# An attention and convolution kernel: the order of the query units and the place where their weights are split

## The diff under test

Unit 1 is now the second half of the tokens for pair 0, and so uses kvqh and kvql; the units after it are (1,0), (2,0), (3,0), (1,1), (2,1), (3,1). The weights of pairs 1 to 3 are split pair by pair: GpSimd multiplies them by the scale in place, ScalarE copies the high part, GpSimd subtracts. Pair 1 goes ahead of the loop, pairs 2 and 3 in sub-units 0 and 1. VectorE's four low parts and ScalarE's four high parts of all pairs together are gone. The query weights are loaded into wo_raw instead of pf, the output weights follow into it in sub-unit 4, and GpSimd's split of the core weights goes from sub-units 0 and 1 to 2 and 3. In `head` three of the four query tiles of unit 1 stand ahead of the first maxima, and not one. The projection of the first tokens waits for one unit more.

```diff
--- before.py
+++ after.py
@@ -56,7 +56,10 @@
     FINISHED_LOW_AT = {(15, 0): 0, (15, 1): 1}
     CENTRE_AT, CENTRED_LOW_AT = {(14, 3): 0, (15, 1): 1}, {(15, 0): 0, (15, 2): 1}
     OUT_WEIGHTS_AT = {(2 * p + 6, 0): p for p in range(PAIRS)}
-    CORE_WEIGHTS_AT = {(0, 3): 0, (1, 1): 1, (1, 3): 2}
+    CORE_WEIGHTS_AT = {(2, 3): 0, (3, 0): 1, (3, 3): 2}
+    QUERY_WEIGHTS_SCALED_AT, QUERY_WEIGHTS_HIGH_AT, QUERY_WEIGHTS_LOW_AT = (
+        {(0, 2): 1, (1, 0): 2}, {(0, 3): 1, (1, 1): 2}, {(1, 0): 1, (1, 3): 2})
+    UNIT_ORDER = [(0, 0), (0, 1)] + [(p, 0) for p in range(1, PAIRS)] + [(p, 1) for p in range(1, PAIRS)]
     LAST_WEIGHTS_AT = (0, 1)
 
 
@@ -115,8 +118,7 @@
         sumt, rect = sb("sumt", [P, 2, QT]), sb("rect", [P, 2, QT])
 
 
-        wq_raw = pf[:].rearrange("p a b -> p (a b)")[:, 0:(PAIRS - 1) * C].rearrange(
-            "p (q t n) -> p q t n", q=PAIRS - 1, t=CT)
+        wq_raw = wo_raw[:, 0:PAIRS - 1, :].rearrange("p q (t n) -> p q t n", t=CT)
         kvq_raw = rbc[:].rearrange("p a b -> p (a b)").rearrange("p (t n) -> p t n", t=CT)
         last_raw = onorm[:]
         v_full, q_full = rbc[:, 0, :].rearrange("p (m n) -> p m n", n=KD), rbc[:, 1, :]
@@ -182,7 +184,7 @@
                 return next(b for b, t in enumerate(self.batches) if t.start <= c < t.stop)
 
         n1, n2 = Norm("n1", [(0, 2), (2, 4)]), Norm("n2", [(0, 1), (1, 2), (2, 3), (3, 4)])
-        wq_hi, wq_lo = sem("wq_hi"), sem("wq_lo")
+        wq_scaled, wq_hi, wq_lo = sem("wq_scaled"), sem("wq_hi"), sem("wq_lo")
         wo_hi, wo_lo = sem("wo_hi"), sem("wo_lo")
         core_hi, core_lo = sem("core_hi"), sem("core_lo")
         last_hi, last_lo = sem("last_hi"), sem("last_lo")
@@ -226,9 +228,9 @@
 
 
         FIRST_MAXIMA = 2 * QT
-        head = [("tile", 1, 0)] + [("max", 0, n) for n in range(3)] + [("tile", 1, 1), ("max", 0, 3), ("tile", 1, 2)]
-        head += [("max", 0, 4), ("max", 0, 5), ("tile", 1, 3), ("max", 0, 6), ("tile", 2, 0), ("max", 0, 7)]
-        head += [("turn values",)] + [("tile", 2, c) for c in range(1, CT)] + [("max", 1, 0), ("max", 1, 1)]
+        head = [("tile", 1, c) for c in range(CT - 1)] + [("max", 0, n) for n in range(3)] + [("tile", 1, CT - 1)]
+        head += [("max", 0, n) for n in range(3, 6)] + [("tile", 2, 0), ("max", 0, 6), ("max", 0, 7), ("tile", 2, 1)]
+        head += [("turn values",), ("tile", 2, 2), ("tile", 2, 3), ("max", 1, 0), ("max", 1, 1)]
 
         def max_tile(s, n):
 
@@ -268,7 +270,7 @@
             return wqh[:, pair - 1], wql[:, pair - 1]
 
         def unit_at(u):
-            return u % PAIRS, u // PAIRS
+            return UNIT_ORDER[u]
 
         def three_pass(pe, bank, hi_lo_pairs, first=True, final=True):
 
@@ -338,7 +340,6 @@
             sp.dma_start(wq_raw, query_w).then_inc(wq_loaded, 16)
             sp.dma_start(last_raw, last_w).then_inc(last_loaded, 16)
             sp.dma_start(core_raw[:].rearrange("p t n -> p (t n)"), core_w).then_inc(core_loaded, 16)
-            sp.dma_start(wo_raw[:], out_w).then_inc(wo_loaded, 16)
             sp.dma_start(first_raw[:], first_w).then_inc(first_loaded, 16)
             sp.dma_start(bias_col[:], bias_w).then_inc(bias_loaded, 16)
 
@@ -368,6 +369,10 @@
             spread_queries_high(1)
             spread_queries_low(1)
             for s in range(SUBS + 1):
+                if s == 4:
+
+                    sp.wait_ge(wq_lo, PAIRS - 1)
+                    sp.dma_start(wo_raw[:], out_w).then_inc(wo_loaded, 16)
                 if s == 2:
 
                     sp.wait_ge(st_made, 2 * STEPS)
@@ -446,6 +451,15 @@
                 pool.tensor_tensor(xl[:, c, half(1)], src, xh[:, c, half(1)].bitcast(F32), ALU.subtract
                                    ).then_inc(norm.low_pool, 1)
 
+            def query_weights_scaled(q):
+
+                pool.tensor_tensor(wq_raw[:, q], wq_raw[:, q], n1.rstd[:].rearrange("p (t n) -> p t n", n=1).to_broadcast(
+                    [P, CT, P]), ALU.mult).then_inc(wq_scaled, 1)
+
+            def query_weights_low(q):
+                pool.wait_ge(wq_hi, q + 1)
+                pool.tensor_tensor(wql[:, q], wq_raw[:, q], wqh[:, q].bitcast(F32), ALU.subtract).then_inc(wq_lo, 1)
+
             def centre_late(c):
 
                 pool.wait_ge(n2.mean_kept, c + 1)
@@ -483,10 +497,17 @@
             centre(n1, 3, centred)
             centred_low(n1, 3, centred)
 
+            pool.wait_ge(wq_loaded, 16)
+            pool.wait_ge(n1.rstd_done, len(n1.batches))
+            query_weights_scaled(0)
+
+            pool.wait_ge(wq_scaled, 1)
             pool.wait_ge(k_hi, 2)
             pool.wait_ge(kv_kept, 1)
             pool.tensor_tensor(ka[KD:P, half(1)], kv_full[0:KD, half(1)], ka[0:KD, half(1)].bitcast(F32),
                                ALU.subtract).then_inc(k_lo_pool, 1)
+            pool.wait_ge(k_lo_pool, 1)
+            query_weights_low(0)
 
             pool.wait_ge(q_hi, 1)
             pool.wait_ge(q_kept, 1)
@@ -513,10 +534,14 @@
                     pool.wait_ge(core_loaded, 16)
                     split(w2h[:, 3 * n:3 * n + 3], w2l[:, 3 * n:3 * n + 3], core_raw[:, 3 * n:3 * n + 3],
                           core_hi, core_lo, n + 1)
+                if step in QUERY_WEIGHTS_SCALED_AT:
+                    query_weights_scaled(QUERY_WEIGHTS_SCALED_AT[step])
+                if step in QUERY_WEIGHTS_LOW_AT:
+                    query_weights_low(QUERY_WEIGHTS_LOW_AT[step])
                 if step in OUT_WEIGHTS_AT:
                     p = OUT_WEIGHTS_AT[step]
 
-                    pool.wait_ge(ring_made, made["queries", PAIRS + p])
+                    pool.wait_ge(ring_made, made["queries", UNIT_ORDER.index((p, 1))])
                     pool.wait_ge(wo_loaded, 16)
                     split(*query_weights(p), wo_raw[:, p, :].rearrange("p (t n) -> p t n", t=CT), wo_hi, wo_lo, p + 1)
                 if step[1] == 1 and step[0] >= 2:
@@ -586,10 +611,10 @@
             first_weights_high(2)
             first_weights_high(3)
 
-            act.wait_ge(wq_loaded, 16)
-            for c in range(CT):
-                act.activation(wqh[:, :, c, :], wq_raw[:, :, c, :], ACT.Copy, scale=n1.rstd[:, c:c + 1]
-                               ).then_inc(wq_hi, 1)
+            def query_weights_high(q):
+                act.wait_ge(wq_scaled, q + 1)
+                hi(wqh[:, q], wq_raw[:, q], wq_hi)
+
             act.wait_ge(ring_made, made["queries", 0])
             first_queries_high(0, slice(0, KD))
             for j in range(HALVES):
@@ -597,6 +622,7 @@
                 hi(ka[0:KD, half(j)], kv_bank[j][0:KD, :], k_hi)
             act.wait_ge(n1.low_pool, CT)
             hi(kv_full[:, half(1)], kv_bank[1], kv_kept)
+            query_weights_high(0)
 
             act.wait_ge(k_lo, 1)
             hi(kv_full[:, half(0)], kv_bank[0], kv_kept)
@@ -625,9 +651,6 @@
                     if k == 2 and s >= 1:
                         keep_outputs(s - 1)
                     act.wait_ge(st_made, g + 1)
-                    if g == 0:
-
-                        act.wait_ge(wq_lo, CT)
                     if g >= 2:
                         act.wait_ge(low_dve, g - 1)
                         act.wait_ge(low_pool, g - 1)
@@ -636,6 +659,8 @@
                     if g >= 2:
                         act.wait_ge(av_made, g - 1)
                     act.activation(ph[:, g % 2, :], scores, ACT.Exp).then_inc(exp_hi, 1)
+                    if (s, k) in QUERY_WEIGHTS_HIGH_AT:
+                        query_weights_high(QUERY_WEIGHTS_HIGH_AT[s, k])
                     if (s, k) in QUERIES_AT:
                         queries_high(QUERIES_AT[s, k])
                     if (s >= 3 and s % 2 == 1 and k == 3 and s < SUBS - 1) or (s, k) == (SUBS - 1, 2):
@@ -737,6 +762,8 @@
 
             def queries(u):
                 ring_bank_free(("queries", u))
+                if u - 2 < PAIRS - 1:
+                    pe.wait_ge(wq_lo, u - 1)
                 for c in range(CT):
                     queries_tile(u, c)
 
@@ -860,8 +887,8 @@
             for kind, *item in head:
                 if kind == "tile":
                     u, c = item
-                    if u == 1:
-                        pe.wait_ge(wq_lo, c + 1)
+                    if u == 2 and c == 0:
+                        pe.wait_ge(wq_lo, 1)
                     queries_tile(u, c)
                 elif kind == "max":
                     s, n = item
@@ -925,7 +952,7 @@
                 if (s, k) in PROJECT_AT:
                     n = PROJECT_AT[s, k]
                     ring_bank_free(("project", n))
-                    pe.wait_ge(o_lo, PAIRS)
+                    pe.wait_ge(o_lo, PAIRS + 1)
                     pe.wait_ge(wo_lo, PAIRS)
                     project_out(n, ring_bank(("project", n)), range(PAIRS)).then_inc(ring_made, 1)
                 if (s, k) in PARTIAL_AT:
@@ -1149,11 +1176,6 @@
             first_weights_low(2)
             first_weights_low(3)
 
-            for c in range(CT):
```

(6 more changed lines are left out.)

## The computation

```python
def _L0_conv_ref(x, query_proj, key_proj, value_proj, out_proj):      # x: 8 x 512 x 32 x 32, 8 heads of 64
    rx = x.reshape(B, C, -1).transpose(0, 2, 1)                        # 1024 tokens of 512 channels
    q = jnp.einsum('bnd,hkd->bnhk', rx, query_proj)
    k = jnp.einsum('bmd,dk->bmk', rx, key_proj)                        # one key and one value for all heads
    attn = jax.nn.softmax(jnp.einsum('bnhk,bmk->bnhm', q, k), axis=-1)
    v = jnp.einsum('bmd,dv->bmv', rx, value_proj)
    o = jnp.einsum('bnhm,bmv->bnhv', attn, v)
    return jnp.einsum('bnhv,dhv->bnd', o, out_proj).reshape(s)
x = x + _L0_conv_ref(_gn(x), ...)      # _gn: group normalisation, 32 groups
x = x + _L1_conv_ref(_gn(x), ...)      # 3x3 convolution whose weight is a product of three factors
```

## The kernel as it stood

| what | value |
|---|---|
| time, median of 3 runs (lowest, highest) | 294.22 us (293.4, 322.41) |
| the profiled execution: time, span of its slowest core | 292.71 us, 290.9 us |
| spans of the 8 cores | 288.2 to 290.9 us |
| busy: PE, PE weight load, DVE, ACT, POOL | 280.0, 228.9, 212.8, 170.3, 155.4 us |
| chain that ended last, by engine | PE 87%, DVE 7%, DMA 3% |
| GpSimd low part of a step (L506), 64 times | mean 1330 ns |
| VectorE maximum (L1106), 120 times | mean 683 ns |
| wo_raw <- out_w, issued at the start | 1024 KB, 15.8 us to landing |

### Profiler output for the unedited kernel

How to read it: one execution, slowest core, us unless ns; L and a number is a source line. 1 busy time by engine, 2 the same in 40 slices (tenths; PEclk the granted TensorE clock), 3 DMA queues, 4 the chain that set the end, 5 groups by cost and what they waited for, 6 DMA issues and landing times.

```text
span 290.9 us, 3698 instructions; the slowest of 8 cores (288.2 to 290.9 us)
## 1 busy us (share of the span) xinstructions
PE 280.0 (96%) x1225; PEld 228.9 (79%) x1225; DVE 212.8 (73%) x345; ACT 170.3 (59%) x208; POOL 155.4 (53%) x136
## 2 busy tenths in 40 slices
PE   7799999999999999999999999999999999989994
PEld 5577877878888888888888878888888888767893
DVE  1887899898768868985995887578766959575053
ACT  1484576676857767776775767555544884124001
POOL 5394357776625575772866566284343798041001
PEclk9759999999999999999999999999999999999999
DMA  6990130022004005002310400220000000000034
GB/s 166 305 296 0 32 80 0 3 67 62 19 25 104 18 1 127 3 19 54 74 21 2 126 1 21 70 59 21 0 1 18 1 20 0 0 0 3 0 146 145
DMA packets 14371, 15.35 MB, mean 53 GB/s; under 512 B 7952, under 2 KB 8976, under 8 KB 14224
## 3 DMA queue, kind: packets, MB, share of 16 engines
q1 hardware_dynamic: 14080, 14.85, 19.3%
q10 hardware_dynamic: 272, 0.26, 0.3%
HBM read 7.41 MB, written 2.13 MB: 33 GB/s over the span
## 4 chain that ended last, share of the span: by engine, by line
PE 87%; DVE 7%; DMA 3%; issue 1%; ACT 1%; SPq 0%; DVEq 0%
PE ring L762 10%; PE st L773 10%; PE st L780 10%; PE ob L799 9%; PE ob L795 9%; PE ob L796 9%; PE ring L277 4%; PE ring L278 4%; PE ring L279 4%; DMA x<-x 2%; DVE pl L1031 2%; PE st L831 2%; DVE nmax L1106 1%; PE st L277 1%; PE st L1016 1%; PE st L278 1%
## 5 line engine op out<-in xcount | busy, mean ns | idle before, releaser
L506 POOL TENSOR_TENSOR pl<-pf,ph 128x512 fp32r<-128x512 f32 x64 | 84.9, 1330 | 71.4 <-ACT ph L638 69.3
L1106 DVE TENSOR_REDUCE nmax<-ring 128x1 f32<-128x512 f32 x120 | 80.0, 683 | 19.0 <-PE ring L762 17.6
L638 ACT ACTIVATE ph<-st 128x1024 fp32r<-128x1024 f32 x64 | 65.6, 1025 | 35.9 <-PE ob L799 35.9
L635 ACT ACTIVATE pf<-st 128x1024 f32<-128x1024 f32 x64 | 65.8, 1028 | 19.5 <-PE st L780 13.1
L1031 DVE TENSOR_TENSOR pl<-pf,ph 128x512 fp32r<-128x512 f32 x64 | 69.6, 1089 | 0.7 <-ACT ph L638 0.3
L773 PE MATMUL st<-qa,ka 128*128 128x512 f32 x128 | 51.0, 398 | 0.0
L780 PE MATMUL st<-qb,kb 65*128 65x512 f32 x128 | 50.9, 397 | 0.0
L799 PE MATMUL ob<-pl,v 128*128 128x512 f32 x128 | 50.4, 394 | 0.4 <-DVE pl L1031 0.4
L795 PE MATMUL ob<-ph,v 128*128 128x512 f32 x128 | 50.6, 395 | 0.0
L796 PE MATMUL ob<-ph,v 128*128 128x512 f32 x128 | 50.2, 392 | 0.0
L762 PE MATMUL ring<-ka,qa 128*128 128x512 f32 x120 | 48.8, 410 | 1.2 <-DVE nmax L1106 1.2
(11 more groups left out here) (198 smaller groups left out, 384.1 us busy)
## 6 DMA issues: line engine op xcount, KB each, us to landing
qa<-qs SPq DMA_DIRECT2D x28, 128.0 KB, 2.9
x<-x SPq DMA_DIRECT2D x4, 512.0 KB, 7.1
qb<-qs SPq DMA_DIRECT2D x14, 128.0 KB, 2.5
rbc<-bounce SPq DMA_DIRECT2D x14, 128.0 KB, 3.4
out<-x SPq DMA_DIRECT2D x7, 256.0 KB, 2.2
wo_raw<-out_w SPq DMA_DIRECT2D x1, 1024.0 KB, 15.8
pf<-query_w SPq DMA_DIRECT2D x1, 768.0 KB, 12.5
core_raw<-core_w SPq DMA_DIRECT2D x1, 576.0 KB, 13.7
```

The costliest lines, as they stand in the source:

```text
L506: pool.tensor_tensor(pl[:, g % 2, cols], pf[:, g % 2, cols], ph[:, g % 2, cols].bitcast(F32), ALU.subtract).then_inc(low_pool, 1)
L635: act.activation(pf[:, g % 2, :], scores, ACT.Exp).then_inc(exp_full, 1)
L638: act.activation(ph[:, g % 2, :], scores, ACT.Exp).then_inc(exp_hi, 1)
L1106: dve.tensor_reduce(nmax2[:, t, j:j + 1], ring_bank(item), AX.X, ALU.max, negate=True).then_inc(max_read, 1)
```

## Forecast, written ahead of the run

TensorE was taken to bound the kernel where the change acts. From 293.7 us before, +0.5 for the head and +0.2 for TensorE waits gave about 294.4 us; the forecast was 294.3 us, range 292.5 to 296.3 us.

## On the chip

Run time went up by 0.95%.

| | before | after |
|---|---|---|
| time, median (lowest) | 294.22 us (293.4) | 296.71 us (296.02) |
| ratio to before, 95% interval | 1 | 1.0095 [1.0067, 1.0123] |
| profiled execution: time, span of its slowest core | 292.71 us, 290.9 us (core 4) | 297.18 us, 295.2 us (core 7) |
| spans of the 8 cores | 288.2 to 290.9 us | 289.3 to 295.2 us |
| busy DVE, POOL | 212.8, 155.4 us | 207.9, 164.2 us |

A forecast was written before the change was run, and what follows sets the result against it.

The forecast's parts named there:

- The later load of 1 MB: In the loop: the later load delays small transfers, but their readers are steps away; put at nothing.
- VectorE's low parts off the path: From 21.69 us on: removing VectorE's 3.59 us on low query weights frees only time TensorE did not wait for.
- The head, +0.5 us: Ahead of the loop: two more tiles delay the next maxima 0.7 us, a closed gap returns 0.2: some 0.5 us longer.
- GpSimd's extra work, +0.2 us: Sub-units 0 and 1: six added operations of about 1.3 us each, three splits leave; perhaps 0.2 us of TensorE waits.
- The projection's extra unit: At the projection: the one more unit it waits for should be ready in time; put at nothing.
- The way named to a slower kernel, 300.5 us,: First sub-units: GpSimd stretches VectorE's half-steps, TensorE waits, again for the late load; 300.5 us, slower by over 2%, chance 0.03.

## Review

### Why the prediction was wrong

The prediction was slightly slower, 294.3 us in a range up to 296.3; the kernel took 296.71 us, 0.95% above before. The step that failed was this: "The later load of 1 MB delays small transfers whose readers are steps away: nothing." That term was put at nothing and cost 2.8 us; the two terms that were given a size, +0.5 and +0.2 us, came out near nothing, so the sum was short by less than that term.

**Main cause.** The 1 MB load of the output weights, moved from the start of the kernel to sub-unit 4, is the whole of the loss, to within the bounds of the runs. With this part alone put into the kernel before, the ratio was 1.0091 [1.0061, 1.0121]; with the whole change and the load issued one sub-unit earlier it was 0.9996 [0.9966, 1.0025]. On core 4 the four spreads (DMAs of 128 KB that copy the next unit's queries into qa) took 7.6 us to land and not 3.0, and the 2 KB row of maxima 4.8 us and not 1.9; TensorE then stood idle 0.6 and 0.5 us for them, on core 7, the slowest, 1.5 and 0.6 us.

**Where the step went astray.** The reader was steps away, and that was too near. The spreads belong to sub-unit 6, and the load stands at the top of sub-unit 4, but the maxima of a sub-unit are made ahead, and the code says so: `ahead_tiles` gives the first two of sub-unit s + 2 at step 3 of sub-unit s. So the first reader of qa is at step 3 of sub-unit 4, three steps behind the load. It needs the first two spreads: on core 4 the second was issued at 84.4 us and is read at 93.2 us, 8.8 us later. It took 3.2 us to land before and 9.3 us behind the load. The row of maxima of sub-unit 5 has less: issued at 91.2 us, it is read at 95.6 us, and it took 4.8 us and not 1.9. The prediction did not name the first reader of each transfer, nor did it set a landing time behind a megabyte against that slack.

**A single megabyte has no one price.** Placed in sub-unit 3 it costs nothing. Ahead of the spreads in sub-unit 4 it costs 1.6 us on the mean of the cores and 2.8 us on the slowest. Behind them the 2 KB of softmax sums comes next, and VectorE reads these ahead of the maxima that TensorE needs: 5.8 us on the mean of the cores, 4.0 us of it waits, and 2.05% of the time. With the load on ScalarE's queue the ratio stayed at 1.0082 [1.0049, 1.0115].

**VectorE's low parts off the path: right.** The 3.59 us that VectorE spent on the low query weights were said to free nothing. They are gone, VectorE is idle 4.17 us in their place, and with the load one sub-unit earlier the time is that of the kernel before.

**The head, +0.5 us: overstated.** Two more query tiles ahead of the first maximum were to make the part before the loop 0.5 us longer. The first maximum was to start 1.2 us later. Measured from ScalarE's first copy of queries on core 4 (25.43 us before, 24.67 after) it came at 3.20 us and not 2.05: 1.15 us later, as forecast. But VectorE's eight maxima, before spread over 5.19 us with gaps, now run in 4.91 us and start 0.44 us behind TensorE's and not 0.66, so their join is 0.65 us later and not 1.1; the next maxima on TensorE come 0.3 us later and not 0.7. On the mean of the cores, from that copy to the first exponential of sub-unit 4 it is 59.7 us before and 59.5 after: head and early loop together cost nothing, where 0.7 us was forecast. What lies ahead of that copy is scattered by core, 22.5 to 25.4 us before and 23.2 to 26.2 us after, and is left out here; the run with the load one sub-unit earlier has it in, at -0.1 us with bounds of about 0.9 us.

**GpSimd's extra work, +0.2 us: nothing, and there was hardly any.** Six operations in sub-units 0 and 1 were counted. By the diff two of the six stand ahead of the loop and four in it. On core 4 these four took 6.0 us (1.3 to 1.7 us each), and the three splits of core weights that left took 5.8 us. GpSimd was busy 11.3 of 15 us from 45 to 60 us and 10.6 before, once 5.00 of 5 us. TensorE had no wait between 45 and 90 us on core 4. So the trace shows no cost, but it doesn't test what more work would do.

**The projection's extra unit: right.** It was put at nothing. From sub-unit 6 on, every stretch of the loop takes the same time on nearly every core in both kernels, and the end behind the last exponential takes 46.8 us before and 46.6 us after, on the mean of the cores.

**The way named to a slower kernel, 300.5 us,** had GpSimd stretching VectorE's half of each step as its main cause, and TensorE again waiting for the late load as an addition. The first did not act: VectorE's low part took 1.06 us on the mean after and 1.09 us before. The second did.

The Trainium skill, "DMA: Bandwidth & Descriptors", section "Queues, rings and completion order", says that each DMA engine consumes a queue's descriptors in ring order. The landing times of the transfers behind the load fit with that, 7.6 us against 3.0, but they don't show it by themselves: a copy issued 0.5 us ahead of the load on the same queue also took 6.2 us, and 3.3 us in the kernel before (core 4). The Trainium skill, same page, section "Issuing engines are not separate DMA queues", says that transfers of all issuing engines run on the same 16 DMA engines and interleave; the trace agrees: with the load issued by ScalarE, spreads issued by SyncE took 8.5 us on core 5, and the ratio was 1.0082.

What stays open: how much order in the queue adds to the delay that sharing the engines alone can give, as the timing of the run with the load on ScalarE's queue moved too; and why equal waits are followed by the lower clock on one core and not on another.

### What to carry to other kernels

Before a bulk load is moved into a loop, list the small transfers issued while it is under way, find the first reader of each (work made ahead may read them sub-units earlier than their names say), and compare the slack with a landing time longer than the profile shows now: here the first transfers that TensorE waits for landed some 2 to 7 us later behind a megabyte, by core. Put the load where none is urgent: here one sub-unit earlier was free, and half of it earlier was free in the time (0.9988 [0.9957, 1.0018]), while another queue was no help. Freeing an engine that the bounding engine never waited for buys nothing, and the moves that make it possible have to be costed as closely as the gain.

### What the runs showed of the hardware

TensorE's granted clock can fall with a single wait, and the loss is then more than the wait. With the load behind the spreads, core 5 was idle 4.70 us, and then matmuls started 0.43 us apart and not 0.23 for some 4 us. With the late load alone in the kernel before, core 5 was idle 3.14 us, and then they started 0.43 us apart for 5 us, with the granted clock at 0.50 of full speed, which is the 1.2 GHz level. With half the load earlier, core 1 was idle 1.54 us, the granted clock was 0.66 in the 5 us from 97.5 us, and 3.5 us were lost in all. The length of the wait alone didn't decide it: core 7 of the kernel after waited 1.53 us and 0.56 us, and core 7 with the load behind the spreads 2.68 us, and the clock stayed at 1.00. In the stretch from sub-unit 4 to 6, cores whose clock fell lost 1.4 to 2.8 us beyond their idle time, the others at most 0.8 us.

A 2 KB transfer, on nearly all cores 1.9 to 2.5 us without a load beside it, took 3.2 to 7.0 us behind a 1 MB load on its queue in sub-unit 4. What that cost was a matter of its reader: on core 4 the row of maxima landed 2.9 us later than before and TensorE waited 0.5 us, while on core 5, with the load behind the spreads, the sums landed 4.8 us later than before and TensorE waited 4.7 us.
